# Eight feed-forward weight loads issued one by one over the last twelve attention steps

**Profile.** How to read it: one execution, slowest core, us unless ns; L and a number is a source line. 1 busy time by engine, 2 the same in 40 slices (tenths; PEclk the granted TensorE clock), 3 DMA queues, 4 the chain that set the end, 5 groups by cost and what they waited for, 6 DMA issues and landing times.

```text
span 750.2 us, 12073 instructions
## 1 busy us (share of the span) xinstructions
PE 716.9 (96%) x3486; PEld 598.3 (80%) x3486; DVE 525.9 (70%) x978; ACT 426.0 (57%) x1684; POOL 356.8 (48%) x331
## 2 busy tenths in 40 slices
PE   6999999989999999999999999999997699999996
PEld 4888778878888888888888888888875577888885
DVE  6877523477777778777877878778786764574536
ACT  4455323567777767767767767767774453323220
POOL 5454421484574474474474474474155559500001
PEclk9999999999999999999999999999997899999998
DMA  9742101456566566556566556565554413100101
GB/s 275 237 162 71 29 28 57 140 160 201 165 201 215 166 185 213 181 171 206 171 186 205 182 177 214 171 178 183 182 170 140 141 43 113 57 1 1 56 1 56
DMA packets 115761, 106.74 MB, mean 142 GB/s; under 512 B 13424, under 2 KB 81520, under 8 KB 115696
## 3 DMA queue, kind: packets, MB, share of 16 engines
q1 hardware_dynamic: 115696, 105.97, 45.0%
HBM read 70.27 MB, written 35.65 MB: 141 GB/s over the span
## 4 chain that ended last, share of the span: by engine, by line
PE 83%; DVE 8%; issue 3%; ACT 2%; DMA 2%; POOL 2%; SPq 1%; POOLq 0%; DVEq 0%; ACTq 0%
PE bank L1259 14%; PE bank L1419 8%; PE bank L1420 7%; PE bank L1421 7%; PE bank L1484 7%; PE bank L1382 7%; PE bank L1384 7%; PE bank L1383 7%; PE bank L1397 7%; PE bank L1269 3%; PE bank L1271 2%; PE bank L1270 2%; POOL k_rstd L529 1%; DMA p_dram<-p_b 1%; PE bank L1302 1%
## 5 line engine op out<-in xcount | busy, mean ns | idle before, releaser
L529 POOL TENSOR_TENSOR q_rstd<-q_ms,neghalf 128x4 f32<-128x4 f32 x64 | 64.5, 1007 | 180.7 <-DVE q_ms L1031 180.3
L778 ACT ACTIVATE sx<-sx,neg_max 128x128 f32<-128x128 f32 x256 | 99.8, 391 | 84.8 <-DVE neg_max L1069 84.8
L1419 PE MATMUL bank<-wo_hi,at_hi 128*128 128x512 f32 x256 | 107.2, 419 | 10.8 <-DVE at_lo L892 10.8
L1420 PE MATMUL bank<-wo_lo,at_hi 128*128 128x512 f32 x256 | 101.9, 398 | 0.0
L1421 PE MATMUL bank<-wo_hi,at_lo 128*128 128x512 f32 x256 | 101.7, 397 | 0.0
L786 ACT ACTIVATE sx<-sx,rsum 128x128 f32<-128x128 f32 x256 | 81.4, 392 | 6.0 <-DVE rsum L1073 6.0
L771 ACT ACTIVATE junk<-bank 128x128 f32<-128x128 f32 x256 | 66.6, 273 | 20.4 <-PE bank L1384 20.2
L1040 DVE TENSOR_TENSOR q_n<-bank,q_rstd 128x512 f32<-128x512 f32 x64 | 44.3, 692 | 40.2 <-POOL q_rstd L529 40.2
L1397 PEld LDWEIGHTS bank<-k_t,q_t 128*128 128x128 f32 x512 | 67.6, 193 | 5.2 <-issue 0.4
L529 POOL TENSOR_TENSOR rstd<-ve,neghalf 128x1 f32<-128x1 f32 (+1 forms) x18 | 11.7, 651 | 124.2 <-DVE ve L1007 118.6
L1382 PE MATMUL bank<-wq_hi_a,x_hi 128*128 128x512 f32 x176 | 68.8, 391 | 1.5 <-DVE x_lo L892 1.5
(11 more groups left out here) (176 smaller groups left out, 1880.0 us busy)
## 6 DMA issues: line engine op xcount, KB each, us to landing
q_dram<-q_b SPq DMA_DIRECT2D x64, 256.0 KB, 2.2
q_t<-q_dram SPq DMA_DIRECT2D x256, 64.0 KB, 2.1
p_dram<-p_b SPq DMA_DIRECT2D x64, 256.0 KB, 2.2
pt<-p_dram SPq DMA_DIRECT2D x256, 64.0 KB, 2.0
raw<-wq_t SPq DMA_DIRECT2D x32, 256.0 KB, 3.1
raw<-wo_t SPq DMA_DIRECT2D x32, 256.0 KB, 3.2
raw<-w SPq DMA_DIRECT2D x24, 256.0 KB, 2.7
cols<-x_cols SPq DMA_DIRECT2D x8, 256.0 KB, 3.1
```

The costliest lines, as they stand in the source:

```text
L529: return pool.tensor_tensor(dst, src, neghalf[:, 0:n], ALU.pow)
L778: ins = act.activation(sx[:, h, :], sx[:, h, :], ACT.Exp, bias=neg_max[:, h:h + 1], accum_out=esum[:, h:h + 1])
L1419: pe.matmul(pb[4][:], at_hi[:, h, :], hi, start=(h == 0), stop=False)
L1420: pe.matmul(pb[4][:], at_hi[:, h, :], lo, start=False, stop=False)
```

**Starting point.**

- time, median of 3 runs: 750.99 us (750.39 to 754.75)
- profiled execution: 751.91 us, span 750.2 us
- busy share of the span: TensorE 96%, VectorE 70%, ScalarE 57%, GpSimd 48%
- median issue to landing: `raw<-w` 2.7 us, `p_dram<-p_b` 2.2 us, `pt<-p_dram` 2.0 us

**Computes.**

```python
q = rmsnorm(x @ q_proj_w.T)            # 32 heads of 128
scores = einsum('bhqd,bhkd->bhqk', q, k) / sqrt(128) + mask
attn = softmax(scores)
out = einsum('bhqk,bhkd->bhqd', attn, v)
x = layernorm(x + out @ o_proj_w.T)
# feed-forward, experts e = 0, 1, 2; w1, w2 are 512 x 512 each
act = f_e(x @ w1[e] + b1[e])           # tanh, gelu, silu
y_e = act @ w2[e] + b2[e]
x = layernorm(x + sum_i top_i * y_chosen_i)
```

**Modification.** Before, loads 0 to 3 are issued together in step 58 (NT - 6), loads 4 and 5 in step 61 and loads 6 and 7 in step 62. Now load 0 is issued in step 52, load 1 in step 54, loads 2 to 5 in steps 59 to 62, one in each, and loads 6 and 7 in step 63. The wait for the last query weights stands ahead of load 0, and that for the last output weights ahead of load 2. GpSimd's program and that of all other engines are the same.

```diff
--- before.py
+++ after.py
@@ -485,13 +485,16 @@
                     q_out(i + 4)
                 if i + 3 < NT:
                     q_in(i + 3)
-                if i == NT - 6:
+                if i == NT - 12:
                     sp.wait_ge(s.wq_lo_done, 4 * G)
+                    load_ff(0, 1)
+                if i == NT - 10:
+                    load_ff(1, 2)
+                if i == NT - 5:
                     sp.wait_ge(s.wo_lo_done, 4 * G)
-                    load_ff(0, 4)
-                if i == NT - 3:
-                    load_ff(4, 6)
-                if i == NT - 2:
+                if NT - 5 <= i < NT - 1:
+                    load_ff(i - NT + 7, i - NT + 8)
+                if i == NT - 1:
                     load_ff(6, 8)
             sp.wait_ge(s.s_done, NT)
             load_ff(8, 24)
```

**Outcome.** Change in run time: +1.4%.

The changed kernel takes 761.83 us (median of 4 runs, 759.48 to 765.94) against 751.43 us for the kernel before beside it (750.39 to 754.75): a ratio of 1.0137, with a 95% interval of 1.0074 to 1.0199. It is slower by over 1%, in the direction that was predicted, but about 10 us and not 3.5 us; the range, up to 758 us, does not hold it. The interval is wide: it puts the loss between 5.6 and 15 us. The profiled execution took 759.48 us, the fastest of the four, with a span of 757.8 us.

The account below looks back on a forecast made before the run. The last attention steps were held by the chain of VectorE, ScalarE and the probabilities' transfers, not TensorE's work. Sum: 751 - 3.5 + 5.6 + about 1.5 = 754.6 us; predicted 754.5, range 749.5 to 758 us.

Parts of the forecast that it names:

- The main cause: Before attention step 62: load 6, issued one step later, delays GpSimd's root for block 4; the step begins 2.1 us late.
- a gain of 3.5 us for taking the burst away: Steps 59 to 63: store of step 59 goes out 1.7 us earlier, VectorE's 3.35 us idle vanishes, everything moves 3.5 us ahead.
- The wait: TensorE ahead of attention step 62: waits for load 6, its split and block 4's root; 5.6 us in the sum.
- The clock: Fifteen products from attention step 62, after TensorE's idle time: lower clock costs about 1.5 us, at most 2.7.
- the delay stayed: After attention step 62: TensorE has hardly a gap, so the delay is not won back.
- the offsetting term: Steps 59 to 63: the 3.5 us taken off the sum for the burst being gone.

**Why the prediction named the right wait and missed its price.**

**The main cause, as predicted.** The loss comes from feed-forward load 6, which the change issues one step later, behind the reads of the last probabilities. GpSimd worked in its program's order: it waited 5.01 us for this load, split it, and only then computed the reciprocal root for the layer norm of block 4, whose input had been ready 8 us before. VectorE waited 8.00 us for the root, and TensorE 8.07 us for what VectorE makes behind it. Moving only loads 6 and 7 to the last step in the kernel before gave 761.08 us against 752.28 (ratio 1.0134), as much as the whole change (1.0137); putting load 6 alone back in the changed kernel brought it down to 753.94 us (1.0029). With all loads left late and only the root put ahead of the split of load 6, VectorE's first wait fell to 0.25 us, and TensorE began attention step 62 5.7 us earlier (39.6 us after the start of its scores of step 60, for 45.2). The time went only to 758.05 us (1.0067). The next root, for block 5, then stood behind two late splits, and VectorE waited 3.44 us for it; in the profiles this kernel takes 194.8 us from the scores of step 60 to the end, 3.6 us more than the one with the burst gone and loads 4 to 7 in their old places (191.2), about the length of this wait. The Trainium skill, "TensorE: Matmul & The Clock Gate", section "Architectural detail: the array is 16× 32×32, not 1× 128×128", says that ScalarE and VectorE take their instructions strictly first in, first out, and GpSimd's cores as well; the trace agrees, with a ready root that waited 8 us behind a split.

**The step that failed: a gain of 3.5 us for taking the burst away.** The prediction counted VectorE's idle time of 3.35 us behind the delayed store of step 59, which stood behind four weight loads in the queue, as time won for everything after it. That idle time did vanish, but the time didn't fall: with the burst gone and loads 4 to 7 in their old places the kernel took 753.22 us against 752.28 (ratio 1.0001, 0.997 to 1.0031), which shuts out 3.5 us. Three readings of the profiles show where the idle time went.

First, the work that came before it was later. In step 60 VectorE's row maximum began 2.2 us behind TensorE's scores in both kernels that leave loads 0 and 1 in the burst, and 4.2 to 4.8 us in all six kernels that issue them in steps 52 and 54. Each of these two loads stands just ahead of a store of probabilities, and the reads behind that store come 3.1 and 3.3 us after it and not 2.2. Moving loads 0 and 1 alone, with half of the burst left, gave 4.4 us too. So the store of step 59 did not go out 1.7 us earlier, as the prediction had it, but 0.6 us later: 560.20 - 557.89 = 2.3 us after the scores of step 60, for 557.98 - 556.29 = 1.7 before. Second, the low half of the probabilities of step 59, which had waited, now took 1.65 us and not 0.69. The timeline of VectorE in the changed kernel has no idle time ahead of it:

```profile
562.23 0.69 DVE L1072 TENSOR_REDUCE neg_max<-sx 128x4 f32<-128x512 f32 x1
...
567.15 1.65 DVE L895 TENSOR_TENSOR pt_lo<-pt,pt_hi 128x512 fp32r<-128x512 f32 x1
...
570.47 0.69 DVE L1072 TENSOR_REDUCE neg_max<-sx 128x4 f32<-128x512 f32 x1
```

The row maximum of step 61 began 570.47 - 557.89 = 12.6 us after the scores of step 60, and 569.48 - 556.29 = 13.2 us before: a gain of 0.6 us, not 3.5. Third, from the same start the reads of the last probabilities ended at 594.39 - 557.89 = 36.5 us in the changed kernel and at 37.2 us in the kernel that keeps the burst and moves only loads 6 and 7 late: 0.7 us. Both took as long to the end (199.9 and 200.1 us). The profile of the kernel before has 39.1 us here, though up to step 62 it runs the same program as the latter; its granted clock was 0.55 in 570 to 580 us and 0.69 in 590 to 600, where the latter had 0.67 and 0.83.

**The wait, sized roughly right.** It was put at 5.6 us: TensorE begins attention step 62 2.1 us later, on top of the 3.5 us of gain. By the profiles, counted from the scores of step 60, it began this step 3.8 us later than in the kernel before (45.2 for 41.45) and 6.6 us later than in the kernel without the burst and with loads 4 to 7 in place (599.47 - 560.84 = 38.6). TensorE's idle time there grew by 8.07 - 0.94 = 7.1 us, but that is more than the delay, since TensorE came to this wait 3.3 us earlier than in the profile before (594.46 - 557.89 = 36.6 us, for 596.19 - 556.29 = 39.9). The kernel that keeps the burst and moves only loads 6 and 7 came 2.7 us earlier as well (595.07 - 557.91 = 37.2), so most of this is no gain from the burst. Of the pieces, 2.7 us from issue to landing was assumed, and 597.24 - 594.43 = 2.8 us passed until the split began. Two took about twice what was assumed: the norm 1.25 us and the low half 1.15, for 0.6 each.

**The clock, sized roughly right.** It was put at 1.5 us, at most 2.7 (fifteen products, each 0.20 us longer, would be 3.0). The fifteen products took 608.83 - 603.13 = 5.7 us for 601.28 - 597.74 = 3.5 before: 2.2 us, at a granted clock of 0.61 for 1.00. From there to the end both kernels took 149 us, so the delay stayed, as predicted. The Trainium skill, "TensorE: Matmul & The Clock Gate", section "HAM oscillation — how this bites in real kernels", describes this pattern: a wait makes the clock fall, and the work behind the wait starts at the lower level. The trace agrees: 8.07 us of idle time, then products 0.43 us apart, at 1.2 GHz.

**What the sum comes to.** Wait and clock with no gain are 5.6 + 1.5 = 7.1 us by the prediction's own terms, 758.1 us, just past its range. Between the kernel without the burst and the changed one, the profiles have 6.6 us for the wait and 2.2 us for the clock, 8.8 us together, and 199.9 - 191.2 = 8.7 us to the end. The medians have 10.4 us for the whole change, with an interval of 5.6 to 15 us. The chance of 0.08 for slower by over 1% was too low for the same reason: the offsetting term was taken as sure, though it rested on idle time of an engine whose own lead the same change was spending.

**What stays open.** The burst was never taken apart without issuing loads 0 and 1 early, so what it costs by itself is not known, and that the early loads are what ate the gain is argued from the profiles and not shown by a time. A gain of up to 2.3 us for taking the burst away lies within the interval; in single profiles that kernel and the one with loads 0 and 1 moved are some 3 us shorter from step 60 on than the kernel before, and a part of this may be the low clock in that one profile. With the root for block 5 moved ahead of the split of load 7 as well, the kernel took 755.12 us against 752.56 (ratio 1.003, 0.9999 to 1.0061), though VectorE still waited 3.63 us for this root; so it isn't shown that this wait is what is left of the loss. Why profiles of kernels with the same program up to step 52 reach that step up to 4 us apart was not found.

**What to carry to other kernels.**

A load whose consumer works in program order on a busy helper engine is due not when its data are needed, but before the next small, urgent instruction behind it in that engine's program: here a root of half a microsecond stood behind the split of a late load, and weights whose products began only some 30 us after this split (at 630.18 us in the changed kernel) cost 10 us. Before moving a load, list what stands behind its consumer. And don't book the idle time of one engine as a gain until the engine that paces the stretch is shown to start earlier; small loads spread ahead of stores on which the next steps wait can spend in advance what the missing burst gives back.

**What the runs showed of the hardware that was not expected.**

One load of 256 KB ahead of a store on the same queue stretched the way from that store's issue to the reads that wait for it from 2.2 us (514.78 to 516.94 in the kernel before) to 3.14 us (516.78 to 519.92 in the changed one), and to 3.1 to 3.3 us in the three other places with one load just ahead; two stretched it to 3.5 us (563.00 to 566.53 with loads 2 and 3 alone in the burst), four to 5.0 us before and to 4.7 us in the kernel with only loads 6 and 7 moved. VectorE's row maximum, counted from TensorE's scores, then stayed 1.2 to 2.2 us later than in the kernel before in all of steps 55 to 60. Why it did not catch up was not found; in the kernel with only loads 6 and 7 moved it was 3.3 us behind the scores in step 52 and 1.8 us in step 54. Between 505 and 560 us the low halves of the probabilities waited 7.2 us in 7 places, for 0.9 us in 3 places before. The two answers, of the waits of VectorE in this stretch (us in total, times, longest), the kernel before first:

```profile
DVE pt_lo L892 <- ACT pt_hi L692: 0.9, 3, 0.4
```

```profile
DVE pt_lo L895 <- ACT pt_hi L695: 7.2, 7, 2.2
```

VectorE's low half took 1.65 us at 567.15, for 0.64 to 0.69 us in most other steps, while GpSimd's split of load 0 ran beside it (566.98 to 568.25); the kernel before has the same at 582.37 (1.71 us). That the two engines hinder each other was not tested by a run.
